# Two attentions rebuilt, an attention's projections reordered, and the shared expert interleaved with the router's logits

### What is the reference?

```python
# x: 32 x 100 x 256, fp32; ctx: 32 x 361 x 256; each line ends in a layer norm with the residual
x = ln(x + tanh_attention(x))       # 16 heads of 64: tanh projections with bias, causal softmax, tanh(ctx @ Wo + bo)
x = ln(x + cross_attention(x, ctx)) # 16 heads of 16, mask, softmax over 361 keys, out @ Wo.T + bo
x = ln(x + quantised_linear(x))     # not changed
x = ln(x + normed_attention(x))     # 16 heads of 16, layer norm of q and k, causal softmax, out @ Wu.T
x = ln(x + sparse_attention(x, ctx))# not changed
x = ln(x + swiglu_shared(x) + swiglu_of_best_expert(x * sigmoid(max(x @ gate_w))))  # 32 experts, top 1
```

### What was edited?

In the tanh attention the output projection is made for two sequences at once with the weights stationary, its result lies with the columns of Wo on partitions, ScalarE adds the bias inside the tanh, and TensorE turns it back; the softmax sums of each half are a step of their own, the second one later; the residual, its sum and the statistics have four buffers. In the cross attention x is turned into a free part of the output's bank, the next sequence's order is k, v, q, and the values have three buffers. In the normed attention the exponentials are turned undivided, TensorE sums them with matmuls by a block of ones, and VectorE divides the output. In the mixture of experts the shared expert begins after two pairs of tiles, the other pairs stand between its first four steps, its weights are loaded after the second group of rows, and the block of one tile comes before the last full one.

```diff
...
+            def denominators(n, t):
+
                 if n == 0 and t == 0:
-                    pe.wait_ge(setup, 2)
+                    pe.wait_ge(setup, 4)
                 pe.wait_ge(*rec_done.at(n, t))
                 for e in range(2):
                     mm = pe.matmul(den[HD * e:HD * e + HD, 0:HALF * S], ones[0:S, :],
                                    pT[:, n % 2, HALF * t:HALF * t + HALF, e, :], start=True, stop=True)
                 mm.then_inc(ov_done.sem, 1)
 
-            def project_out(n):
-                if n == 0:
+            def project_out(m, k):
+
+                if m == 0 and k == 0:
                     pe.wait_ge(wo_in, 16)
-                pe.wait_ge(*o_done.at(n, 2))
-                pe.wait_ge(*ypre_done.at(n, 0))
+                if k == 0:
+                    pe.wait_ge(*o_done.at(2 * m + 1, 2))
+                    pe.wait_ge(*z_done.at(2 * m, 0))
                 for c in range(PAIRS):
-                    mm = pe.matmul(yo[0:S, 0:D], oT[:, n % 2, c, :], wo[:, c, :], start=(c == 0), stop=(c == PAIRS - 1))
+                    mm = pe.matmul(yo[:, 2 * S * k:2 * S * (k + 1)], wo[:, c, k * P:(k + 1) * P], oT[:, m % 2, c, :],
+                                   start=(c == 0), stop=(c == PAIRS - 1))
                 mm.then_inc(yo_done.sem, 1)
+
+            def turn_out(m):
+
+                pe.wait_ge(*y_done.at(m, KD))
+                for i in range(2):
+                    for k in range(KD):
+                        mm = pe.transpose(yo[0:S, D * i + P * k:D * i + P * (k + 1)], yT[:, k, S * i:S * (i + 1)], ident[:, :])
+                    mm.then_inc(yt_done.sem, 1)
 
...
+                    project_out(n // 2 - 1, 1)
                 if here:
                     values(n, 0)
+                    denominators(n, 0)
                 if far:
                     project_qk(g, 4 * u)
...
+                    denominators(n, 1)
                 if more:
                     project_v(n + 1, 0)
                     scores(n + 1, 1)
...
-                    project_out(n)
+                if n >= 2 and n % 2 == 0:
+                    turn_out(n // 2 - 1)
+                if here and n % 2:
...
 
         @block.scalar
         def _(act):
@@ -443,9 +467,13 @@
                                sc[r % 2][0:S, 0:HALF * S].rearrange("p (c s) -> p c s", s=S), ACT.Exp,
                                scale=HD ** -0.5).then_inc(exp_done.sem, 1)
...
+            def tanh_y(m, k):
+                if m == 0 and k == 0:
+                    act.wait_ge(bo_in, 16)
+                act.wait_ge(*yt_done.at(m, 0))
+                act.wait_ge(*yo_done.at(m, KD))
+                act.activation(yT[:, k, :], yo[:, 2 * S * k:2 * S * (k + 1)], ACT.Tanh,
+                               bias=bos[:, k:k + 1]).then_inc(y_done.sem, 1)
 
...
             def normalise(n, t):
 
                 if t == 0:
...
-
-            def add_bias(n):
-                if n == 0:
-                    dve.wait_ge(bo_in, 16)
-                dve.wait_ge(*yo_done.at(n, 1))
-                dve.tensor_tensor(ypre[:, n % 2, :], yo[0:S, 0:D], bos[0:S, :], ALU.add).then_inc(ypre_done.sem, 1)
+                dve.tensor_tensor(oT[:, n // 2 % 2, HALF * t:HALF * t + HALF, S * (n % 2):S * (n % 2 + 1)],
+                                  ov[t][:, 0:HALF * S].rearrange("p (c s) -> p c s", s=S),
+                                  rec[:, t, :].rearrange("p (c s) -> p c s", s=S), ALU.mult).then_inc(o_done.sem, 1)
...
+    VB = 3
+    XC = slice(256, 256 + KD * S)
...
             def turn_x(m, u):
                 n = 2 * m + u
                 pe.wait_ge(*xq_in[u].at(m, 1))
-                pe.wait_ge(*z_done.at(n, -2))
-                pe.wait_ge(*v_done.at(n, 0))
                 for k in range(KD):
-                    mm = pe.transpose(proj[:, k * S:(k + 1) * S], xq[:, u, k * P:(k + 1) * P], ident[0:S, 0:S])
-                mm.then_inc(proj_done.sem, 1)
+                    mm = pe.transpose(ov[:, XC.start + k * S:XC.start + (k + 1) * S], xq[:, u, k * P:(k + 1) * P],
+                                      ident[0:S, 0:S])
+                mm.then_inc(xtr_done.sem, 1)
 
             def project_q(m, u):
                 n = 2 * m + u
                 pe.wait_ge(*xT_done.at(n, 1))
+                pe.wait_ge(*v_done.at(n, 3))
                 for c in range(KD):
...
                 n = 2 * m + u
...
                     pe.wait_ge(*cT_in[u].at(m, 1))
-                    pe.wait_ge(*qm_done.at(n, 1))
+                    pe.wait_ge(*z_done.at(n, -2))
                 else:
                     pe.wait_ge(*kT_done.at(n, 1))
                 for k in range(KD):
...
                 pe.wait_ge(*oT_done.at(n, 1))
                 pe.wait_ge(*z_done.at(n, 0))
                 if ahead:
-                    pe.wait_ge(*v_done.at(n + 2, 3))
+                    pe.wait_ge(*qm_done.at(n + 2, 1))
                 for k in range(KD):
                     mm = pe.matmul(proj[0:S, 0:D], oT[:, u, k * S:(k + 1) * S], wo[:, k, :], start=(k == 0), stop=(k == KD - 1))
                 mm.then_inc(yo_done.sem, 1)
@@ -828,33 +859,36 @@
...
                 for r in range(4):
+                    turning = (r >= 2 and here) or (r < 2 and behind)
+                    weighing = (r == 3 and here) or (r < 3 and behind)
                     if here:
                         scores(m, u, r)
-                    turning = (r >= 2 and here) or (r < 2 and behind)
-                    weighing = (r == 3 and here) or (r < 3 and behind)
+                    if ahead:
+                        (lambda: project_k(*following, 0), lambda: project_k(*following, 1),
+                         lambda: project_v(*following, 1), lambda: project_q(*following))[r]()
                     if turning:
                         turn(*lag(m, u, r, 2), 0)
                     if weighing:
-                        values(*lag(m, u, r, 3))
-                    if ahead:
-                        (lambda: turn_x(*following), lambda: project_k(*following, 0),
-                         lambda: project_v(*following, 0), lambda: project_v(*following, 2))[r]()
+                        values(*lag(m, u, r, 3), 2 * following[0] + following[1] if ahead else B - 1)
                     if turning:
                         turn(*lag(m, u, r, 2), 1)
-                    if ahead and r < 3:
-                        (lambda: project_q(*following), lambda: project_k(*following, 1),
-                         lambda: project_v(*following, 1))[r]()
+                    if ahead and r == 1:
+                        project_v(*following, 0)
+                    if ahead and r == 2:
+                        project_v(*following, 2)
                     if behind and r == 3:
                         project_out(*prev(m, u), ahead)
                     if turning:
                         turn(*lag(m, u, r, 2), 2)
+                    if ahead and r == 0:
+                        turn_x(*following)
...
                 n = 2 * m + u
-                pe.wait_ge(*pn_done.at(n, r + 1))
+                pe.wait_ge(*exp_done.at(n, 4 * r + 4))
                 if r % 2 == 0:
...
+                                   vm[:, u, 8 * half_heads + 2 * j + e, :], pT[:, r, j * S:(j + 1) * S],
                                    start=(e == 0), stop=(e == 1))
+                if e == 1:
+                    sums = slice(DEN + half_heads * S, DEN + (half_heads + 1) * S)
+                    for d in range(2):
+                        for j in range(4):
+                            mm = pe.matmul(ov[32 * j:32 * j + 32, sums], od[:, d, :], pT[:, r - 1 + d, j * S:(j + 1) * S],
+                                           start=(d == 0), stop=(d == 1))
...
                         turn_x(*shift(m, u, 3))
+                    if r == 3 and there(m, u, 0):
+                        values(m, u, 0)
 
...
@@ -1653,25 +1694,17 @@
                 act.wait_ge(*tr_done.at(n, r - 3))
                 for j in range(4):
                     act.wait_ge(*mx_done.at(n, 4 * r + j + 1))
-                    act.activation(p[:, r, j, :], sm[:, r, j, :], ACT.Exp, bias=nb[:, r, j:j + 1], scale=-1.0,
-                                   accum_out=den[:, r, j:j + 1]).then_inc(exp_done.sem, 1)
+                    act.activation(p[:, r, j, :], sm[:, r, j, :], ACT.Exp, bias=nb[:, r, j:j + 1],
+                                   scale=-1.0).then_inc(exp_done.sem, 1)
 
...
-            def probabilities(m, u, r):
-                n = 2 * m + u
-                dve.wait_ge(*exp_done.at(n, 4 * r + 4))
-                dve.reciprocal(rec[:, r, :], den[:, r, :]).then_inc(rec_done.sem, 1)
-                dve.wait_ge(*rec_done.at(n, r + 1))
-                dve.tensor_tensor(p[:, r, :, :], p[:, r, :, :], last_bcast(rec[:, r, :], S), ALU.mult).then_inc(pn_done.sem, 1)
+                dve.tensor_copy(pT[:, r, :], tr[0:S, 0:4 * S]).then_inc(cd_done.sem, 1)
+
+            def weigh(m, u):
+
+                n = 2 * m + u
```

(114 more changed lines are left out.)

194 lines of the change are left out of this document (92 added, 102 removed).

### Where does the old version spend its time?

The page is one execution under the profiler, slowest core; times in us unless marked ns, Lnnn a source line. Parts: engine busy times, 40 slices in busy tenths (PEclk is TensorE's granted clock), DMA queues, the critical chain, the costliest instruction groups (busy, mean ns, idle before and its releaser), DMA issues. The chain is left out here.

```text
span 3614.9 us, 69105 instructions
## 1 busy us (share of the span) xinstructions
PE 2963.2 (82%) x22352; PEld 1872.9 (52%) x22352; DVE 2344.4 (65%) x10199; ACT 2043.9 (57%) x6419; POOL 1436.6 (40%) x2200
## 2 busy tenths in 40 slices
PE   8999996899999963588886688888888888699992
PEld 4555553566666642244443354445445444466992
DVE  2444444566666669466663999999999999431212
ACT  3233331566666640377773798988899998421110
POOL 0222222355555545455562444444444544220005
PEclk9999998899999986688885788988988898689996
DMA  2000001111111101100001000000000000142993
GB/s 71 17 21 17 17 12 43 35 38 44 38 42 38 44 28 37 45 24 22 25 23 44 15 22 19 23 22 19 22 19 22 19 22 15 64 185 72 336 333 101
DMA packets 106146, 185.56 MB, mean 51 GB/s; under 512 B 10734, under 2 KB 89070, under 8 KB 100526
## 3 DMA queue, kind: packets, MB, share of 16 engines
q1 hardware_dynamic: 97614, 169.20, 14.1%
q0 software_dynamic: 2400, 6.56, 0.5%
q10 hardware_dynamic: 5760, 5.25, 0.4%
HBM read 143.35 MB, written 37.62 MB: 50 GB/s over the span
## 5 line engine op out<-in xcount | busy, mean ns | idle before, releaser
L3064 DVE MAX8 sa_cand<-sa_s 128x8 f32<-128x45 f32 (+3 forms) x3328 | 399.8, 190 | 33.2 <-ACT sa_s L2910 33.2
L700 POOL TENSOR_SCALAR ca_p<-ca_p,ca_rec 100x361 f32<-100x361 f32 x512 | 284.1, 574 | 328.3 <-DVE ca_rec L978 328.3
L880 ACT ACTIVATE ca_p<-ca_sm,ca_nb 100x361 f32<-100x361 f32 x512 | 301.8, 591 | 190.7 <-DVE ca_nb L964 182.7
L2669 POOL TENSOR_SCALAR sa_s<-sa_s,sa_unit,sa_nu 128x361 f32<-128x361 f32 (+1 forms) x416 | 261.4, 644 | 204.3 <-DVE sa_nu L3156 204.3
L2793 PE MATMUL sa_tr<-sa_ident,sa_s 128*128 128x128 f32 (+3 forms) x1248 | 232.0, 307 | 111.8 <-ACT sa_pT L2944 97.6
L964 DVE CUSTOM_DVE_ANT_0 ca_sm<-ca_sc,ca_mb 100x361 f32<-100x361 f32 x512 | 251.9, 525 | 53.7 <-PE ca_sc L787 53.7
L2926 ACT ACTIVATE sa_spare_a<-sa_s,sa_nu 128x361 bf16<-128x361 f32 (+1 forms) x416 | 247.2, 595 | 56.0 <-DVE sa_nu L3158 55.8
L2918 ACT ACTIVATE sa_s<-sa_s,sa_nt 128x361 f32<-128x361 f32 (+1 forms) x416 | 248.1, 608 | 22.2 <-DVE sa_nt L3117 22.1
L2793 PEld LDWEIGHTS sa_tr<-sa_ident,sa_s 128*128 128x128 f32 (+3 forms) x1248 | 166.4, 162 | 181.4 <-ACT sa_pT L2944 126.5
L2659 POOL TENSOR_TENSOR sa_over<-sa_cand,sa_tc 128x280 f32<-128x280 f32 (+3 forms) x128 | 99.4, 776 | 402.8 <-DVE sa_tc L3083 265.1
L286 POOL TENSOR_SCALAR_AFFINE_SELECT ta_pT<-ta_pT 100x400 f32<-100x400 f32 x128 | 66.5, 543 | 464.7 <-ACT ta_pT L442 464.7
(11 more groups left out here) (308 smaller groups left out, 7320.3 us busy)
## 6 DMA issues: line engine op xcount, KB each, us to landing
me_we<-m_experts SPq DMA_DIRECT2D x40, 1024.0 KB, 7.5
me_wd<-m_experts SPq DMA_DIRECT2D x40, 512.0 KB
ca_cTs<-cT SPq DMA_DIRECT2D x32, 361.0 KB
sa_cTs<-cT SPq DMA_DIRECT2D x32, 361.0 KB
rows_in<-me_zeros SPq DMA_DIRECT2D x1, 7168.0 KB
ea_xe<-rows_in SPq DMA_DIRECT2D x40, 128.0 KB
rows_out<-ea_ye ACTq DMA_DIRECT2D x40, 128.0 KB, 7.4
ca_ms<-mask SPq DMA_DIRECT2D x32, 141.0 KB
```

The source lines that it names most:

```text
L700: ins = pool.tensor_scalar(p[:, r, j, :], p[:, r, j, :], rec[:, r, j:j + 1], 1.0, ALU.mult, ALU.mult)
L880: act.activation(p[:, r, j, :], sm[:, r % 2, j, :], ACT.Exp, bias=nb[:, r % 2, j:j + 1], scale=-1.0, accum_out=den[:, r, j:j + 1]).then_in ...
L2669: pool.tensor_scalar(s[0:rows, u, i, :], s[0:rows, u, i, :], unit[0:rows, :], nu2[0:rows, i:i + 1], ALU.mult, ALU.add).then_inc(p_done.sem, 1)
L3064: ins = dve.max(cand[0:rows, i, q, :], s[0:rows, u, i, PART[q]:PART[q + 1]])
```

### How long did it take before?

| what | value |
|---|---|
| median of 3 runs | 3619.7 us (3614.86 to 3621.28) |
| profiled execution | 3616.59 us, span 3614.9 us |
| TensorE busy | 2963.2 us (82%) |
| VectorE, ScalarE, GpSimd busy | 2344.4, 2043.9, 1436.6 us |
| 180 to 540 us (tanh attention) | TensorE busy 87.4 to 88.2 of each 90 us, granted clock 1.00 |
| 720 to 1260 us (cross attention) | TensorE busy 81.5 to 81.9 of each 90 us, clock 1.00 |
| 1530 to 1890 us (normed attention) | TensorE busy 73.6 to 74.9 of each 90 us, clock 0.87 to 0.89 |
| 3150 to 3240 us (router, shared expert) | TensorE busy 88.97 of 90 us, clock 0.80 |

### What happened to the run time?

Faster: a run takes 4.3% less time than it did.

The changed kernel takes 3463.2 us (median of 4 runs, 3455.78 to 3465.08) against 3618.3 us before: a ratio of 0.9568, 95% interval 0.9551 to 0.9585. It is faster by 155 us, twice what was forecast.

What follows compares the result with a forecast made beforehand. The prediction took TensorE to bound every block touched. Gains of 22 us (tanh attention), 27 (cross attention), 20 (normed attention) and 8 (router) summed to 77 us, giving 3543 us, range 3488 to 3598 us.

Steps and rivals of the forecast that it cites:

- the sum over two rows of waits: Cross attention: waits for turned x (23.5 us) and copied keys (8.7 us) go, 1.3 us a sequence, 41 us for 32.
- new waits: Cross attention: new waits for the one projection bank return some of the 41 us, leaving 27 us.
- that clause: Normed attention: shorter waits should also raise the clock from 0.88; no separate size was given.
- the new sums: Normed attention: the sums add as many matmuls as the values have, costing 1.6 us a sequence.
- the term that it named: Router: TensorE's 19.7 us wait for the rows; 8 us taken, as the shared expert still needs its weights.
- their 0.95 us: Tanh attention: cheaper output projection and removed reciprocal wait, less added transposes, gain near 0.95 us a sequence, 30 us for 32.
- the unpaired end: Tanh attention: the unpaired end costs some of the 30 us gain, leaving 22 us.
- The rival feared most: Normed attention's waits stay, sums add 51 us, cross attention gains nothing: 3640 us; slower by over 0.2% had chance 0.06.

### Why the forecast had the direction right and half of the size

**The main cause.** The change took away TensorE's stops in two attentions, and the stops cost more than the forecast read from them. In the cross attention, with 77.7 us the largest part, the clock stood at 1.00 before and after; there it was the sum of all stops behind copies of other engines, 1.96 us in each sequence of 21.3 us before and 0.16 of 18.8 us after, that is 58 us for 32 sequences, and the length of the one for x was decided by ScalarE's order of work. Three runs show that on either side: the old block with ScalarE's copy of x moved ahead of one copy and one exponential gained 27.6 us, and the new block with x turned late lost 88 us with that copy behind two exponentials (3550.8 us) and 6 us with it ahead of them (3469.1 us). In the normed attention the stops cost the clock as well, which stood at 0.87 to 0.89: with only four idle matmuls per sequence put into the waits of the old block it was 1.00 and the kernel took 3473.4 us, where the old block without them comes to about 3463.2 + 54.5 = 3518 us: 45 us less, and by the block's own starts 51 of its 54.5 us, with none of the rewritten arithmetic.

**Cross attention, forecast 27 us, measured 77.7.** The step that failed is the sum over two rows of waits. It took the waits for the turned x (23.5 us) and the copied keys (8.7 us), 41 us for 32 sequences, and then gave a third of them back to new waits. The same list, of the kernel before from 720 to 1260 us, had three more:

```profile
L774 PE MATMUL ca_proj<-ca_wv,ca_cTs 128*128 128x256 f32 x208 | 58.8, 405 | 6.2 <-DVE ca_vm L949 6.2
L813 PE MATMUL ca_ov<-ca_pT,ca_vm 128*32 128x100 f32 x1620 | 55.9, 255 | 2.6
L825 PE MATMUL ca_proj<-ca_wo,ca_oT 128*100 128x256 f32 x100 | 27.0, 392 | 8.2 <-DVE ca_vm L949 8.2
```

They stand ahead of the values' projections, the weighted values and the output projection; all five are 49.2 us in 25 sequences, 63 us for 32. The window row already said it, with TensorE idle in 8.1 to 8.5 of each 90 us. And almost nothing was given back: the new block idles 0.6 to 0.8 of 90 us. Of these stops the one for x was tried alone (27.6 us); the others are read from the rows. That leaves some 20 us in which TensorE was counted as busy. Its busy time per sequence fell from 19.36 us to 18.62 us for the same matmuls; the timelines show a group of four transposes taking 0.51 us ahead of a stop, and the next group starting 0.40 to 0.44 us after it where there is none. The length of a stop is not what counts there: with x's stop cut from 0.94 to 0.08 us in the old block the busy time stayed at 19.36 us, and with a stop of 0.91 us for k rebuilt in the new one (3484.3 us) it was 18.64 us. Whether it is the number of stops or the new order of the groups stays open; no run tells them apart.

**Normed attention, forecast 20 us, measured 54.5.** The waits were named rightly, and that shorter ones should raise the clock. The step that failed is the size given to that clause: nothing was put into the sum for it. The sum took both waits as gone, 2.2 us a sequence, and paid 1.6 us for the new sums. But the wait for the minima stayed (21.0 us in 23 sequences, 0.9 us each), and TensorE's idle time fell by 1.35 us a sequence, from 2.34 to 0.99; the sums cost less than forecast, 25.9 us of overlapping records in 23.5 sequences, at most 1.1 us each. These two terms as measured give 8 us for 32 sequences, not 20. A sequence went from 13.4 to 11.5 us all the same, as TensorE's busy time fell by 0.5 us with the sums added: the same matmuls ran faster, at a granted clock of 0.94 to 0.98 in place of 0.87 to 0.89. It could have been read before: the projection of k and q, right behind the waits, had a median record of 1061 ns where its shortest was 592, and took 3.32 us a sequence on average where it took 1.96 at the upper level; 1.36 us in each of 32 sequences would be 43 us. In the changed kernel it takes 2.52 us. So the changed kernel did not come by its time as the one with idle matmuls did. That one had the clock at 1.00 and took 11.9 us a sequence; the changed kernel takes 11.0 to 11.4 us in most sequences and 12.3 to 12.7 in 8 of the last 25, where the clock falls (to 0.54 over the projection at 1569.06 us, which takes 3.58 us). What idle matmuls in its own last wait would bring was not tried. ScalarE's shorter exponentials, a rival that the numbers would have borne (one starts every 0.27 us in place of 0.36, 1.4 us a sequence), are nothing: with their sums kept the kernel took 3461.8 us.

**Router, forecast 8 us, measured 9.9, for a reason that was not forecast.** The forecast took 8 us from the wait for the first rows. That wait did not shorten: 19.66 us before, 20.86 us after. The gain is read as the clock again. Between the first turned tile and the first expert TensorE runs 586 matmul records in both kernels, and was busy 165.9 us before and 155.4 us after, at a clock of 0.90 and 0.96. The timelines show it: from one pair of tiles to the next it took 2.45 us before, up to the last pairs; after, 1.28 us once the shared expert's first step stands ahead of them. The granted clock reads 0.50 from 3151 to 3184 us and 1.00 from 3187 to 3240 us before, 0.50 from 3008 to 3019 us and 1.00 from 3021 to 3045 us after.

```profile
3174.27 1.09 PE L3460 MATMUL me_yo<-me_ident,me_acc 128*128 128x128 f32 x4
3175.16 1.75 PE L3469 MATMUL me_cnt<-me_gw,me_xT 128*128 128x32 f32 x8
3176.72 1.09 PE L3460 MATMUL me_yo<-me_ident,me_acc 128*128 128x128 f32 x4
```

```profile
3015.04 3.76 PE L3531 MATMUL me_g<-me_xT,me_sw 128*128 128x512 f32 x4
3018.59 2.39 PE L3536 MATMUL me_up<-me_xT,me_sw 128*128 128x512 f32 x4
...
3022.06 0.63 PE L3499 MATMUL me_yo<-me_ident,me_acc 128*128 128x128 f32 x4
3022.53 0.98 PE L3508 MATMUL me_cnt<-me_gw,me_xT 128*128 128x32 f32 x8
3023.34 0.63 PE L3499 MATMUL me_yo<-me_ident,me_acc 128*128 128x128 f32 x4
```

The first fence is the kernel before, the second the one after. No run tried this part alone, and that the forecast came near is luck: the term that it named gave nothing.

**Tanh attention, forecast 22 us, measured 10.7.** The terms were near: the output projection went from 3.6 to 46.8 / 16 = 2.9 us a sequence (forecast 2.8), the transposes cost 4.8 / 16 = 0.3 us as forecast, and of the wait of the sums for the reciprocal, 0.45 us, 0.06 us of idle time are left in the steady part. The step that failed is to take their 0.95 us for all 32 sequences. In the steady part a sequence went from 18.30 to 17.62 us, 0.68 us less; some 0.1 us went to records that the change did not touch (those of the values' projection went from 602 to 612 ns). In the last five no projections of q and k are left to fill, and the same wait of 2.14 us stands in both kernels. By the last sums the gain is 17.2 us (602.17 against 584.97 us), where 30 us were forecast; the unpaired end then gives back 6.5 us (8 were taken for it), as the last pair's projection, tanh and turning now lie behind one another, the projection at a granted clock of 0.68: 8.31 us for two turns of it that took 2.87 and 2.97 us at 1.00 shortly before.

```profile
590.77 8.31 PE L396 MATMUL ta_yo<-ta_oT,ta_wo 128*128 128x200 f32 x32 [4.91 <-DVE ta_oT L525]
599.98 0.64 PE L405 MATMUL ta_yo<-ta_ident,ta_yT 128*100 128x128 f32 x4 [0.90 <-ACT ta_yT L475]
```

The rival feared most, that the normed attention's waits stay while the sums come on top, did not occur: the wait for the divided probabilities went, though that for the minima stayed, and so much clock came back that the sums did not show. The total came out at half of what was measured, but the four parts missed both ways.

### What carries over to other kernels?

Where TensorE sets the pace, take its idle time from the window row, not from the one or two longest waits, and look for the same instruction at two lengths: here a median record far above the shortest (1061 against 592 ns) went with a granted clock of 0.87 to 0.89 in the block and of 0.53 over one of its projections, and the loss stood in a row that has no wait of its own. The sign fails where every record is slow: the router's turned tiles had 421 ns as shortest and median before, at a granted clock of 0.50, and 272 and 273 after, where it was 1.00 from 3021 to 3045 us. When a stop is behind a copy, look at the copying engine's order first; moving one small copy ahead of an exponential and another copy was worth 27 us here without any new buffer. Idle matmuls in a wait that can't be removed are an experiment of a few lines that tells clock from waiting.

### What did the runs show of the hardware?

In the old normed attention TensorE was busy 82 to 83% of the time with waits for VectorE of 0.96, 0.81 and 0.27 us within about 4 us in the sequence shown above, and the projection behind them took 1.96 us in 2 of 32 sequences, at a granted clock of 1.00 in the one at 1587.23 us, and 2.9 to 3.7 us in the others, at 0.53 in the one at 1707.54 us. With matmuls of no use in two of those waits the granted clock was 1.00 in each 90 us from 1440 to 1710 us, against 0.87 to 0.89. Here idle work more than paid for itself: the old block with it took 438.8 us, without it 489.6 us.

A stop of 0.94 us in each sequence of the cross attention, among three of 0.24 to 0.35 us, left the clock at 1.00 in each 90 us from 720 to 1260 us. With one of 1.64 us in each sequence the clock was 1.00 in one window of 90 us and 0.92 to 0.96 in the four behind it, and the kernel was 88 us slower than the changed one: a sequence took about 20.7 us where the clock held and 22.0 to 22.2 us where it fell, against 18.77.
